# Another order for the products of the first four tiles in a graph-attention layer, with one weight rest moved to VectorE

## The edit

It concerns the first four tiles (`HEAD`) and the start. TensorE's order becomes: leading products (x hi by W_gcnb hi) of tiles 0 and 1, both remaining transposes, W_gcnb's rest products of tiles 0 and 1, leading and rest-of-weight products of tiles 2 and 3, then the products of x's rests of all four tiles; in later tiles too the x lo products come last. VectorE takes W_gcnb's rest in place of GpSimd, then x's four rests, then the four products with a_sa, which stood between the rests before. y of tiles 0 and 1 goes to `acc_e`, h of tiles 0 and 1 to two `tr` banks, with the waits that follow from this. The warm-up products are twice as many of half the width.

```diff
-    WARM = (7, 1, 1)
+    WARM = (14, 2, 1)
...
         def bank_g(t):
-            return acc_e[t % 2] if 2 <= t < HEAD else acc_g[t % 2]
+            return acc_e[t] if t < 2 else acc_g[t % 2]
 
         def bank_e(t):
-            return acc_g[t % 2] if t < 2 else acc_e[t % 2]
+            return tr[2 + t] if t < 2 else acc_e[t % 2]
...
-            pool.wait_ge(w_gcnb_hi, 1)
-            nc.gpsimd.tensor_tensor(w_lo[:, :, C_G:C_G + D], w_raw[:, :, C_G:C_G + D],
-                                    w_hi[:, :, C_G:C_G + D].bitcast(F32), ALU.subtract).then_inc(w_gcnb_lo, 1)
             pool.wait_ge(w_sa_hi, 1)
...
+                if HEAD + 2 <= t < HEAD + 4:                       # transpose_x
+                    pe.wait_ge(h_lo_ready, t - HEAD - 1)
...
             def project_g(t):
-                begin_g(t)
-                end_g(t)
-
-            def begin_g(t):
+                leading_g(t)
+                multiply_lo(bank_g(t), t, C_G, G_COLS)
+                rest_g(t)
+
+            def leading_g(t):
                 pe.wait_ge(xT_hi_ready, t + 1)
-                if HEAD <= t < HEAD + 2:
-                    pe.wait_ge(h_lo_ready, t - HEAD + 1)
...
             def project_e(t):
-                if t < HEAD:
-                    pe.wait_ge(y_lo_ready, t + 1)
+                if t < 2:
+                    pe.wait_ge(xT_lo_ready, t + 3)
+                elif t < HEAD:
+                    pe.wait_ge(y_lo_ready, t - 1)
                 else:
                     pe.wait_ge(h_lo_ready, t - 1)
...
                 multiply_hi(bank_e(t), xT_hi, t, 0, E_COLS, True)
-                multiply_hi(bank_e(t), xT_lo, t, 0, E_COLS, False)
                 if t == 0:
                     pe.wait_ge(w_sa_lo, 1)
                     pe.wait_ge(score_w_lo, 1)
-                multiply_lo(bank_e(t), t, 0, E_COLS).then_inc(proj_e_done, 1)
+                multiply_lo(bank_e(t), t, 0, E_COLS)
+                multiply_hi(bank_e(t), xT_lo, t, 0, E_COLS, False).then_inc(proj_e_done, 1)
...
             def keep_busy(count):
                 for _ in range(count):
-                    nc.tensor.matmul(acc_g[1][:], e_hi[:, 0, 0:P], e_hi[:, 0, 0:4 * P], start=True, stop=True)
+                    nc.tensor.matmul(acc_g[1][:, 0:2 * P], e_hi[:, 0, 0:P], e_hi[:, 0, 0:2 * P], start=True, stop=True)
...
-            begin_g(0)
-            begin_g(1)
+            leading_g(0)
+            leading_g(1)
             transpose_x(2)
-            end_g(0)
             pe.wait_ge(gate_w_lo, 1)
             transpose_x(3)
-            end_g(1)
-            project_g(2)
-            project_g(3)
+            pe.wait_ge(w_gcnb_lo, 1)
+            for t in range(2):
+                multiply_lo(bank_g(t), t, C_G, G_COLS)
+            for t in range(2, HEAD):
+                leading_g(t)
+                multiply_lo(bank_g(t), t, C_G, G_COLS)
+            for t in range(HEAD):
+                rest_g(t)
             project_e(0)
...
-            split_x(2)                                             # ScalarE
-            take_y(0)
-            split_x(3)
-            take_y(1)
-            take_y(2)
-            take_y(3)
+            for t in range(2, HEAD):
+                split_x(t)
+            for t in range(HEAD):
+                take_y(t)
...
-            nc.vector.memset(e_hi[:, 0].bitcast(F32), 0.0).then_inc(warm_ready, 1)
-            split_x(0)
+            nc.vector.memset(e_hi[:, 0, 0:2 * P].bitcast(F32), 0.0).then_inc(warm_ready, 1)
...
-            split_x(1)
+            dve.wait_ge(w_gcnb_hi, 1)
+            nc.vector.tensor_tensor(w_lo[:, :, C_G:C_G + D], w_raw[:, :, C_G:C_G + D],
+                                    w_hi[:, :, C_G:C_G + D].bitcast(F32), ALU.subtract).then_inc(w_gcnb_lo, 1)
+            for t in range(HEAD):
+                split_x(t)
...
-            multiply_a(0, 0)
-            multiply_a(0, 1)
-            split_x(2)
-            multiply_a(1, 0)
-            multiply_a(1, 1)
-            split_x(3)
+            for k in range(KC):
+                for side in range(2):
+                    multiply_a(k, side)
```

More of the change, by code:

```diff
@@ L326, in begin_g, with rest_g @@
                 multiply_hi(bank_g(t), xT_hi, t, C_G, G_COLS, True)
+            def rest_g(t):
                 pe.wait_ge(xT_lo_ready, t + 1)
[L328 to L334, removed]
+                multiply_hi(bank_g(t), xT_lo, t, C_G, G_COLS, False).then_inc(proj_g_done, 1)
             def project_e(t):
-                if t < HEAD:
-                    pe.wait_ge(y_lo_ready, t + 1)
+                if t < 2:
+                    pe.wait_ge(xT_lo_ready, t + 3)
+                elif t < HEAD:
+                    pe.wait_ge(y_lo_ready, t - 1)
                 else:
@@ L348, in project_e @@
                     pe.wait_ge(score_w_lo, 1)
-                multiply_lo(bank_e(t), t, 0, E_COLS).then_inc(proj_e_done, 1)
+                multiply_lo(bank_e(t), t, 0, E_COLS)
+                multiply_hi(bank_e(t), xT_lo, t, 0, E_COLS, False).then_inc(proj_e_done, 1)
             def multiply_hi(ps, xt, t, col, cols, first):
                 for k in range(KC):
-                    nc.tensor.matmul(ps[:, 0:cols], xt[:, t % PRO, k * P:(k + 1) * P], w_hi[:, k, col:col + cols],
-                                     start=(first and k == 0), stop=False)
+                    last = nc.tensor.matmul(ps[:, 0:cols], xt[:, t % PRO, k * P:(k + 1) * P],
+                                            w_hi[:, k, col:col + cols], start=(first and k == 0),
+                                            stop=(not first and k == KC - 1))
+                return last
             def multiply_lo(ps, t, col, cols):
                 for k in range(KC):
-                    last = nc.tensor.matmul(ps[:, 0:cols], xT_hi[:, t % PRO, k * P:(k + 1) * P],
-                                            w_lo[:, k, col:col + cols], start=False, stop=(k == KC - 1))
-                return last
+                    nc.tensor.matmul(ps[:, 0:cols], xT_hi[:, t % PRO, k * P:(k + 1) * P], w_lo[:, k, col:col + cols],
+                                     start=False, stop=False)
             def keep_busy(count):
                 for _ in range(count):
-                    nc.tensor.matmul(acc_g[1][:], e_hi[:, 0, 0:P], e_hi[:, 0, 0:4 * P], start=True, stop=True)
+                    nc.tensor.matmul(acc_g[1][:, 0:2 * P], e_hi[:, 0, 0:P], e_hi[:, 0, 0:2 * P], start=True, stop=True)
             pe.wait_ge(warm_ready, 1)
```

## What the kernel has to compute

```python
# x: 2048 x 256, adj: 2048 x 2048 (0/1), float32
type_sum = adj @ x
attn_a = sigmoid(concat([type_sum, x], 1) @ Wa.T + ba)      # one gate per node
attn_b = sigmoid(concat([type_sum, x], 1) @ Wb.T + bb)
h = x @ W_sa
scores = (h @ a_sa[0, :256])[:, None] + (h @ a_sa[0, 256:])[None, :]
e = where(adj != 0, exp(-leaky_relu(scores, 0.01)), 0)
x_a = (e / (e.sum(1, keepdims=True) + 1e-5)) @ h
x_b = adj @ (x @ W_gcnb) + b_gcnb
out = layernorm(x + sigmoid(attn_a * x_a + attn_b * x_b))
```

## Baseline

| | before |
|---|---|
| median of 3 runs | 195.11 us |
| profiled execution: its own time / its span | 195.09 us / 193.3 us |
| TensorE (PE) busy | 185.3 us, 96% |
| VectorE (DVE) busy | 159.9 us, 83% |
| ScalarE (ACT) busy | 143.2 us, 74% |
| GpSimd (POOL) busy | 53.3 us, 28% |
| chain that ended last | PE 94%, DVE 3% |

### One profiled run, no edit

One profiled execution on the slowest core, in us unless ns is written; L12 is line 12 of the kernel. 1 busy time (PEld: TensorE's weight loads), 2 busy tenths in 40 slices (PEclk: granted clock), 3 DMA queues, 4 the chain that ended last, 5 costly groups with the idle time before them and its releaser, 6 DMA issues.

```text
span 193.3 us, 4345 instructions
## 1 busy us (share of the span) xinstructions
PE 185.3 (96%) x1519; PEld 183.0 (95%) x1519; DVE 159.9 (83%) x454; ACT 143.2 (74%) x343; POOL 53.3 (28%) x75
## 2 busy tenths in 40 slices
PE   7899999999999999999999999999999999999980
PEld 5699999999999999999999999999999999999970
DVE  1787887889999999888888888887988888887653
ACT  2558999999979788787878787878787878642320
POOL 1620011020232606151515142424222232323131
PEclk9999999999999999999999999999999999999996
DMA  5699699969999998939694949484925000000100
GB/s 174 208 202 227 148 204 148 88 109 178 186 271 184 137 157 134 192 61 142 107 187 75 180 67 178 79 169 79 146 54 109 31 0 27 3 31 0 31 27 27
DMA packets 41398, 22.97 MB, mean 119 GB/s; under 512 B 34312, under 2 KB 39072, under 8 KB 41376
## 3 DMA queue, kind: packets, MB, share of 16 engines
q1 hardware_dynamic: 38352, 12.99, 34.6%
q0 software_dynamic: 2480, 9.18, 28.9%
q10 hardware_dynamic: 544, 0.52, 0.8%
HBM read 20.58 MB, written 2.11 MB: 117 GB/s over the span
## 4 chain that ended last, share of the span: by engine, by line
PE 94%; DVE 3%; issue 0%; POOLq 0%; ACT 0%; POOL 0%
PE acc_e L446 16%; PE acc_g L422 16%; PE acc_e L439 16%; PE acc_e L441 15%; PE acc_g L425 15%; PE acc_e L353 4%; PE acc_g L353 4%; PE acc_e L358 2%; PE acc_g L364 2%; PE tr L309 2%; PE acc_g L358 2%; DVE e_full L680 1%; PE tr L454 1%; PE acc_g L420 1%; DVE e_lo L641 0%
## 5 line engine op out<-in xcount | busy, mean ns | idle before, releaser
L422 PE MATMUL acc_g<-y,adjT 128*128 128x260 f32 x256 | 64.3, 283 | 0.0
L439 PE MATMUL acc_e<-h,e_hi 128*128 128x258 f32 x256 | 62.3, 281 | 0.0
L441 PE MATMUL acc_e<-h,e_hi 128*128 128x256 f32 x240 | 60.0, 282 | 0.0
L425 PE MATMUL acc_g<-y,adjT 128*128 128x256 f32 x240 | 59.5, 280 | 0.0
L573 ACT CAST e_hi<-e_full 128x512 fp32r<-128x512 f32 x64 | 39.7, 621 | 26.5 <-PE acc_e L446 24.9
L555 ACT ACTIVATE expo<-sl_row,score_n 128x256 f32<-128x256 f32 x112 | 50.5, 499 | 0.0
L735 DVE TENSOR_TENSOR e_lo<-e_full,e_hi 128x512 fp32r<-128x512 f32 x64 | 44.0, 687 | 7.0 <-ACT e_hi L573 6.8
L422 PEld LDWEIGHTS acc_g<-y,adjT 128*128 128x128 f32 x256 | 48.2, 188 | 0.0
L439 PEld LDWEIGHTS acc_e<-h,e_hi 128*128 128x128 f32 x256 | 47.7, 190 | 0.0
L425 PEld LDWEIGHTS acc_g<-y,adjT 128*128 128x128 f32 x240 | 45.4, 189 | 0.0
L441 PEld LDWEIGHTS acc_e<-h,e_hi 128*128 128x128 f32 x240 | 45.1, 188 | 0.0
(11 more groups left out here) (89 smaller groups left out, 226.4 us busy)
## 6 DMA issues: line engine op xcount, KB each, us to landing
adj_in<-in_adj_dram POOLq DMA_DIRECT2D x16, 512.0 KB, 6.0
x_in<-in_x_dram SPq DMA_DIRECT2D x8, 256.0 KB, 4.4
out_dram<-row SPq DMA_DIRECT2D x16, 128.0 KB, 1.7
sl_row<-sl_dram POOLq DMA_DIRECT2D x1, 768.0 KB, 7.0
w_raw<-in_L_gnn_W_gcnb_dram ACTq DMA_DIRECT2D x1, 256.0 KB, 4.0
w_raw<-in_L_gnn_W_sa_dram ACTq DMA_DIRECT2D x1, 256.0 KB, 4.2
expo<-in_L_gnn_a_sa_dram SPq DMA_DIRECT2D x1, 256.0 KB, 4.8
adj_turned<-adj_in SPq DMA_TRANSPOSE x16, 5.0
```

Of the source, the lines that this page charges most:

```text
L422: last = nc.tensor.matmul(ps_g[:, 0:D + 4], blk, y[:, j, HI_PASS_G], start=(j == 0), stop=(j == TILES - 1))
L425: last = nc.tensor.matmul(ps_g[:, FEAT], blk, y[:, j, LO_PASS], start=False, stop=False, skip_group_check=True)
L439: nc.tensor.matmul(ps_e[:, 0:D + 2], blk, h[:, j, HI_PASS_E], start=(j == 0), stop=False)
L441: nc.tensor.matmul(ps_e[:, FEAT], blk, h[:, j, LO_PASS], start=False, stop=False, skip_group_check=True)
```

## On the chip

New time over old: 0.9964, so close to no change.

The changed kernel takes 194.12 us in the median of 22 runs, beside 195.08 us before (22 runs); the ratio is 0.9964, with a 95% interval of 0.9953 to 0.9976, so it is faster by 0.36%, 0.70 us; the two medians are 0.96 us apart. The forecast was 194.35 us. Four runs with a lower granted clock (0.967 to 0.976), two of the changed kernel and two of the last experiment, took 203.28 to 204.58 us and are left out of every ratio.

A forecast was written before the change was run, and what follows sets the result against it. TensorE was taken to bound the kernel after the head; VectorE's queue would start the W_sa products at 10.65 instead of 11.39 us, 0.75 us earlier, so 195.11 - 0.75 = 194.35 us, between 193.8 and 195.1.

The forecast's parts named there:

- TensorE stands still once: In the head, TensorE's only wait was 0.76 us before tile 2's products at 9.70, for VectorE's rest of x.
- TensorE keeps what it gains: After the head, TensorE is always busy from 40 to 185 us, so the 0.75 us gain arrives undiminished.
- VectorE sets the start of the W_sa products: At the head's end, VectorE, not TensorE, lets the W_sa products start, at about 10.65 instead of 11.39 us.
- VectorE's queue from 6.57 us: On VectorE: W_gcnb's rest 0.69 to 0.9, x's rests 1.65, a_sa products 1.4, rounding 0.2; done at 10.5 to 10.7 us.
- The end: Last term of VectorE's sum in the head: rounding of the a_sa columns, 0.2 us.
- TensorE's own 24 products: TensorE's head work before W_sa from 6.5 us: products 2.9, transposes 0.45, slow first products about 0.5; about 10.3 us.
- The other side: At tiles 2 to 5, late y rests on VectorE make TensorE wait again; about 195.6 us, slower given 0.10.

The follow-up runs named there:

- the last experiment: The changed kernel with each a_sa product over 32 of W_sa's 256 columns, part of the scores left out; 193.32 us profiled, another run 193.78.

## Looking back

### Why the prediction was right

**The main cause.** In the kernel before, TensorE stood still in the head for x's rests, which stood on VectorE behind products with a_sa that took 0.90 and 1.49 us beside GpSimd's two subtractions, instead of 0.41. The timeline before:

```profile
6.31 1.29 POOL L275 TENSOR_TENSOR w_lo<-w_raw,w_hi 128x512 fp32r<-128x512 f32 x1 [4.76 <-ACT w_hi L530]
...
6.97 0.90 DVE L680 CUSTOM_DVE_ANT_0 e_full<-w_raw,expo 128x256 f32<-128x256 f32 x1
...
7.56 1.45 POOL L278 TENSOR_TENSOR w_lo<-w_raw,w_hi 128x512 fp32r<-128x512 f32 x1
...
10.71 0.30 PEld L353 LDWEIGHTS acc_e<-w_hi,e_lo 128*128 128x128 f32 x2 [0.24 <-DVE e_lo L641]
```

The last row is a second wait: besides the 0.76 us at tile 2, TensorE's weight load waited 0.24 us for x's rest of tile 3. The forecast said that TensorE stands still once, and missed it. The change lets TensorE do the products of four tiles that need no rest of x first, and ends the stretch of the a_sa products. The first product with W_sa starts at 10.37 instead of 11.39 us, and this 1.02 us is still there at the last 16 products (chains before and after):

```profile
185.69 1.91 PE tr L454 x16
...
184.63 1.91 PE tr L455 x16
```

The starts of TensorE's pairs of products account for it. They follow each other every 0.24 us where nothing delays them. Before, the pair at 9.70 comes 0.95 us later than that after the one at 8.51, and the pair at 10.72 comes 0.20 later after the one at 10.28; the pairs right after these two (10.04, 11.06, 11.39) lose another 0.3 us together. After the change the W_sa products at 10.37 come 0.45 us later than two pairs from 9.44 on would have it. The difference is 1.00 us of the 1.02.

Both parts are needed for the whole gain. With TensorE's and ScalarE's order and the banks alone the kernel took 194.52 us, and its trace shows a third to a half of the gain; with VectorE's and GpSimd's part alone it took 196.07, a microsecond more than before. TensorE's order and the banks were not tried apart.

**TensorE keeps what it gains: right.** The forecast took a gain in the head to arrive at the end undiminished, as TensorE is busy without a gap from 40 us on. The difference between the two traces is 1.02 us at 10 us and 1.06 at 185.

**VectorE sets the start of the W_sa products: right, but 0.28 us too late, and not by the path that was added up.** The forecast added up VectorE's queue from 6.57 us (W_gcnb's rest, the four rests of x, the four a_sa products, the rounding of their columns) and had 10.65 us; the trace has 10.37. The chain of waits after has the terms:

```profile
6.50 0.72 PE acc_e L349 x4
7.22 0.23 PE tr L308 x2
...
7.48 0.38 ACT e_hi L493
...
7.88 0.31 DVE e_lo L640
...
8.22 0.41 DVE e_lo L640
...
8.64 0.33 DVE e_full L682
...
10.05 0.18 DVE w_hi L693
10.23 0.14 issue
10.37 0.48 PE tr L349 x2
```

Three terms were too long. VectorE was free at 6.47 and not at 6.57. W_gcnb's rest was counted at 0.69 to 0.9 us and let the next operation begin at 7.07, after 0.60. The four rests of x were counted at 1.65; they took from 7.07 to 8.56, 1.49. Two operations in a row overlap by some hundredths (0.68 us long, the next start after 0.60; 0.41 long, the next start after 0.34), and durations had been added where starts follow each other sooner. The four a_sa products, 1.4 counted, took from 8.56 to 9.94 without the last one's 0.08. The end was counted too short: from 9.94 over the rounding to TensorE's start it is 0.43 us, where 0.2 was counted.

W_gcnb's rest, a term of that sum, isn't on the chain. The chain goes through TensorE's transposes of tiles 2 and 3 and ScalarE's rounding to x's rest of tile 2 at 7.88, which VectorE could have begun about 0.1 us sooner (an estimate: the two rests before it start at 7.07 and 7.41 us, 0.34 apart). So the move cost VectorE nothing here: with that rest back on GpSimd, VectorE waited 0.67 us for ScalarE at the same place.

**TensorE's own 24 products: about 10.3 counted, about 10.07 measured.** That is when TensorE begins its 0.30 us of waiting. With a_sa products of 32 columns this wait is gone.

**Which part ends the stretch.** The forecast named both the new place of the a_sa products and the move of the weight's rest, and gave neither a share. The traces say that either alone does somewhat more than half of it. The W_sa products start 4.88 us after the first weight product before, 4.58 with TensorE's order and the banks alone, 4.20 with the weight's rest moved too, 4.12 with the a_sa products behind x's rests instead, and 3.87 with all. Behind x's rests the products start at about 8.6 us, when GpSimd is nearly done even with two subtractions; between x's rests and with one subtraction, only one of them is stretched, to 0.85 us. The medians (194.52, 194.12, 194.33 and 194.12 us for the last four) don't resolve this: the differences are within the intervals of their ratios (0.9969, 0.9956, 0.9961 and 0.9964, each about 0.0013 either way). These shares rest on one trace each.

**The other side didn't come.** It was feared that VectorE's y rests, behind the whole a_sa chain, would hold TensorE at tiles 2 to 5. After the start at 10.37 TensorE works without a gap: from 10.4 to 34.0 us the trace has it busy for 23.60 of 23.60 us.

**The size.** 0.75 us was forecast (11.39 - 10.65 is 0.74); 0.70 is the ratio's, 0.96 the medians', 1.06 the traces'. The ratio is below the others by five of its 20 runs of the changed kernel, which were about 1.2 us longer, from a cause that stays open. That the forecast agrees so well with the ratio is partly luck: its mechanism gave 0.28 us too little, and the five runs took away about as much.

### What to carry to other kernels

Where one engine is the bound and stands still at the start, look at the queue of the engine that it waits for: what stands ahead of the awaited operation, and whether it is slow by itself or beside another engine. Give the bound engine work that needs none of it first, before reordering the feeder: here the feeder's new order alone made the kernel slower by 1.0 us, and together they gained 0.7 (by the ratio) to 1.1 us (by the trace). Add up a queue by start-to-start times of such rows, not by durations, and ask of each operation whether it waits for another engine: what stands ahead of such a wait may be free.

### What the runs showed of the hardware

In these traces a VectorE operation with both inputs in SBUF is stretched beside GpSimd's subtraction, and one that reads one input from PSUM isn't: the a_sa product took 1.49 us instead of 0.41, while x's rest (from PSUM) took 0.41 at 6.48 us beside the same work, and four of them 1.57 together beside it after the change. As far as GpSimd's rows can say, the stretch isn't a factor: all six stretched products, of 0.66 to 1.50 us, end 0.27 to 0.29 us after the subtraction that they ran beside (start plus duration: 7.87 after 7.60 and 9.30 after 9.01 us before the change; 7.77 after 7.49, 9.20 after 8.92, 8.51 after 8.23 and 9.27 after 8.98 in the experiments), so what one costs goes by how long the subtraction still has to run. GpSimd's subtraction took 1.45 and 1.47 us where it began while such a product was running, and 1.28 or 1.29 otherwise, also beside products that began after it. The Trainium skill, page "SBUF — State Buffer", section "Who interferes with whom", says that a VectorE instruction with two SBUF inputs contends with a GpSimd instruction that reads SBUF, and one with at most one such input, outside certain fast modes, doesn't; these rows agree.

What stands ahead of the first weight product takes a different time from execution to execution: it came between 5.92 and 6.63 us in the eight traces, in which the work ahead of it differs by little, so single starts that differ by a tenth of a microsecond say little. In two of the traces with TensorE's new order the second pair of x tiles landed after TensorE was ready for it (waits of 0.20 and 0.17 us on TensorE). The new order needs these tiles earlier (transposes at 7.06 instead of 7.54 us); whether that makes the five longer runs wasn't tried.
